# Another beginning for a windowed channel-attention kernel: how its first chunk is prepared

## The edit

The one-hot table now lies on all 128 partitions in four quarters of 32 rows, in the buffer of the patches instead of `z`, and the taps are repeated four times. Eight build steps take the place of 16; each makes eight matmuls, two for each row quarter, into one of two halves of PSUM, and one ScalarE copy of 1,536 columns takes a step out. The edge rows of `z` are loaded on the queue of the images, after the last band of the first pair. The first chunk's mix alternates through four PSUM buffers; its pads are written before the variance, its patches are normalised in four steps of half a row of windows, and mix starts after two of them. ScalarE calls the square root once ahead of its use, and each consumer waits for the taps and the table separately. The new semaphores' declarations are left out here.

```diff
 TAP_ROWS = 32
-PX = 4
+PX = 2
+TILES = P // TAP_ROWS
+BUILDS = HW // (PX * TILES)
 def units():
-    order = [("build", n) for n in range(HW // PX)] + [("mean", 0), ("var", 0)]
-    order += [("mix", 0, g) for g in range(COLS)] + [("dw", 0, v) for v in range(3 * HALF // SPLIT)]
+    order = [("mean", 0), ("var", 0)]
+    order += [("dw", 0, v) for v in range(3 * HALF // SPLIT)]
     for i in range(STEPS):
...
-        hot_b = z[0:TAP_ROWS].rearrange("p c w -> p (c w)")[:, 0:HW * K].rearrange("p (x k) -> p x k", k=K)
+        hot_b = patches[:].rearrange("p b w k -> p (b w k)")[:, 0:BUILDS * PX * K].rearrange("p (x k) -> p x k", k=K)
         loaded = qkv[:].rearrange("p a k w c -> p (a k w c)").rearrange("p (r w) -> p r w", w=W)
         first = [loaded[:, n * BAND:(n + 1) * BAND] for n in range(6)] + [staged[:, n] for n in range(2)]
-        work = [psum("work0", [P, 2, 512]), psum("work1", [P, 2, 512])]
-        pair_ps = psum("pair_ps", [P, 2, 512])
+        unit_ps = psum("unit_ps", [P, 4, 512])
+        rest_ps = psum("rest_ps", [P, 4, 512])
+        banks = [unit_ps, rest_ps]
+        work = [unit_ps[:, 0:2], unit_ps[:, 2:4]]
+        quarter = [half[:, 2 * m:2 * m + 2] for half in banks for m in range(2)]
+        pair_ps = rest_ps[:, 0:2]
         turn_ps, proj_ps = pair_ps[:, 0], pair_ps[:, 1]
-        score_ps = psum("score_ps", [P, 2, 512])
+        score_ps = rest_ps[:, 2:4]
         gate_ps = score_ps[:, :, BATCH * C:]
         x_in = [sem(f"x_in{n}") for n in range(BANDS)]
         consts_in = sem("consts_in")
         taps_in = sem("taps_in")
+        hot_in = sem("hot_in")
         edges_in = sem("edges_in")
...
+        def evacuate_first(engine, copy, g):
+
+            engine.wait_ge(first_full[g % 4], g // 4 + 1)
+            copy(z[0:NPATCH, :, 4 * g:4 * g + 4].rearrange("p c (b t) -> p c b t", t=2),
+                 quarter[g % 4][0:NPATCH, :, 0:2 * QKV].rearrange("p t (b c) -> p c b t", b=2)
+                 ).then_inc(first_free[g % 4], 1)
+
         def evacuate_mix(engine, copy, n, g):
...
                 sp.dma_start(first[n], halves[0, :, n * BAND:(n + 1) * BAND, :]).then_inc(x_in[n], 16)
+            sp.wait_ge(x_in[BANDS - 1], 16)
+            sp.dma_start(z[NPATCH:K].rearrange("p c w -> p (c w)"), edges[0]).then_inc(edges_in, 16)
             prefill(0)
...
         def _(act):
-            act.dma_start(tap_w[0:TAP_ROWS], taps).then_inc(taps_in, 16)
-            act.dma_start(hot_b, hot).then_inc(taps_in, 16)
+            act.dma_start(tap_w[:], taps).then_inc(taps_in, 16)
+            act.dma_start(hot_b, hot).then_inc(hot_in, 16)
             act.dma_start(consts[:], weights).then_inc(consts_in, 16)
-            act.dma_start(z[NPATCH:K].rearrange("p c w -> p (c w)"), edges[0]).then_inc(edges_in, 16)
             def copy(to, of):
                 return nc.scalar.activation(to, of, ACT.Copy)
-            def evacuate_build(n):
-
-                unit = ("build", n)
-                wait_full(act, unit)
-                copy(dw[0:K, :, n * PX:(n + 1) * PX].rearrange("p c (a x) -> p a x c", a=2),
-                     work[buffer(unit)][0:K, :, 0:2 * QKV].rearrange("p a (x c) -> p a x c", x=2)
-                     ).then_inc(free[buffer(unit)], 1)
+            def evacuate_build(m):
+
+                act.wait_ge(built, m + 1)
+                px = PX * TILES
+                copy(dw[0:K, :, m * px:(m + 1) * px].rearrange("p c (r x) -> p c r x", x=PX),
+                     banks[m % 2][0:K, :, 0:PX * QKV].rearrange("p r (x c) -> p c r x", x=PX)).then_inc(dw_ready, 1)
...
-            for n in range(HW // PX):
-                evacuate_build(n)
+            for m in range(BUILDS):
+                evacuate_build(m)
+            act.wait_ge(zeroed, 1)
+            nc.scalar.activation(small[:, 6:7], zeros[:, 0:1], ACT.Sqrt)
             act.wait_ge(x_in[0], 16)
             act.wait_ge(x_in[1], 16)
             copy(T[:, 1:, 1:1 + W], loaded[:, 0:BAND + 1]).then_inc(first_copied, 1)
             deviation(0)
-            act.wait_ge(zeroed, 1)
             for g in range(0, COLS, 2):
-                evacuate_mix(act, copy, 0, g)
+                evacuate_first(act, copy, g)
             for v in range(0, 6, 2):
...
                     dve.wait_ge(first_copied, 1)
+                    dve.wait_ge(built, BUILDS)
                 if band == 0:
                     pad(T[:, :, 0:W + 2:W + 1], pair)
                     pad(T[:, 0:1, :], pair)
                 if band == BANDS - 1:
                     pad(T[:, BAND + 1:, :], pair)
-                if n:
+                if n == 1:
+                    dve.wait_ge(first_full[3], COLS // 4)
+                if n > 1:
                     wait_full(dve, ("mix", n - 1, COLS - 1))
-            def normalise(n, b):
+            def normalise(n, b, at=0, size=COLS):
                 pair = n // BANDS
-                rows = T[:, b * WS:b * WS + PATCH, :]
+                rows = T[:, b * WS:b * WS + PATCH, at * WS:]
                 line = rows.ap[1][0]
-                windows = bass.AP(rows.tensor, rows.offset, [rows.ap[0], [WS, COLS], [line, PATCH], [1, PATCH]])
-                last = nc.vector.tensor_scalar(patches[:, b].rearrange("p w (r c) -> p w r c", r=PATCH), windows,
-                                               norm[:, pair, 0:1], norm[:, pair, 1:2], ALU.subtract, ALU.mult)
+                windows = bass.AP(rows.tensor, rows.offset, [rows.ap[0], [WS, size], [line, PATCH], [1, PATCH]])
+                last = nc.vector.tensor_scalar(patches[:, b, at:at + size].rearrange("p w (r c) -> p w r c", r=PATCH),
+                                               windows, norm[:, pair, 0:1], norm[:, pair, 1:2], ALU.subtract, ALU.mult)
                 if b == 1:
-                    last.then_inc(patches_ready, 1)
+                    last.then_inc(patches_ready if at + size == COLS else half_ready, 1)
...
-            dve.wait_ge(taps_in, 16 * 2)
-            wide = tap_w[0:TAP_ROWS]
+            dve.wait_ge(taps_in, 16)
+            wide = tap_w
             nc.vector.tensor_tensor(wide[:, 0], wide[:, 0], wide[:, 1], ALU.mult).then_inc(taps_ready, 1)
...
             centre(0)
+            pads(0)
             variance(0)
             normaliser(0)
-            pads(0)
-            normalise(0, 0)
-            normalise(0, 1)
+            for at in (0, COLS // 2):
+                for b in range(2):
+                    normalise(0, b, at, COLS // 2)
             for g in range(1, COLS, 2):
-                evacuate_mix(dve, copy, 0, g)
+                evacuate_first(dve, copy, g)
             pads(1)
...
-            def build_dw(n):
-
-                unit = ("build", n)
-                to = take(unit)
-                for m in range(PX):
-                    last = nc.tensor.matmul(to[0:K, m // 2, m % 2 * QKV:(m % 2 + 1) * QKV], hot_b[:, n * PX + m, :],
-                                            tap_w[0:TAP_ROWS, 0], start=True, stop=True)
-                last.then_inc(full[buffer(unit)], 1)
+            def build_dw(m):
+
+                if m > 1:
+                    pe.wait_ge(dw_ready, m - 1)
+                for x in range(PX):
+                    for r in range(TILES):
+                        rows = slice(r * TAP_ROWS, (r + 1) * TAP_ROWS)
+                        last = nc.tensor.matmul(banks[m % 2][0:K, r, x * QKV:(x + 1) * QKV],
+                                                hot_b[rows, m * PX + x, :], tap_w[rows, 0], start=True, stop=True)
+                last.then_inc(built, 1)
...
                     pe.wait_ge(patches_ready, n + 1)
+                mix_group(to, g).then_inc(full[buffer(unit)], 1)
+
+            def mix_group(to, g):
+
                 for b in range(2):
...
                             start=True, stop=True)
-                last.then_inc(full[buffer(unit)], 1)
+                return last
+
+            def mix_first(g):
+
+                if g >= 4:
+                    pe.wait_ge(first_free[g % 4], g // 4)
+                if g == 0:
+                    pe.wait_ge(half_ready, 1)
+                    wait_free(pe, ("mean", 0))
+                    wait_free(pe, ("var", 0))
+                if g == COLS // 2:
+                    pe.wait_ge(patches_ready, 1)
+                mix_group(quarter[g % 4], g).then_inc(first_full[g % 4], 1)
             def depthwise(n, v):
                 unit = ("dw", n, v)
                 to = take(unit)
-                if v == 0:
-                    wait_free(pe, ("build", HW // PX - 2))
-                    wait_free(pe, ("build", HW // PX - 1))
+                if v == 0 and n == 0:
+                    for m in range(4):
+                        pe.wait_ge(first_free[m], COLS // 4)
+                if v == 0 and n:
                     wait_free(pe, ("mix", n, COLS - 2))
                     wait_free(pe, ("mix", n, COLS - 1))
+                if v == 0:
                     pe.wait_ge(edges_in, 16 * (1 + sum(n >= m for m in EDGE_CHUNKS)))
...
```

(20 more changed lines are left out.)

## The computation

```python
def layer(x, w_qkv, b_qkv, w_dw, b_dw, temperature, w_mlp, b_mlp, w_proj, b_proj):
    # x: (4, 64, 128, 128) f32; heads 4, windows of 8 x 8 pixels
    y = group_norm(x, groups=32)                     # over 2 channels and the image
    qkv = einsum('bchw,oc->bohw', y, w_qkv) + b_qkv  # 64 -> 192 channels
    qkv = depthwise_conv3x3(qkv, w_dw) + b_dw        # zero padding of 1
    q, k, v = windows(qkv)                           # each (n, head, 16, 64)
    attn = softmax(einsum('nhcx,nhdx->nhcd', q, k) * temperature)
    out = einsum('nhcd,nhdx->nhcx', attn, v)
    gate = gelu(einsum('nhcx,yx->nhcy', v, w_mlp) + b_mlp)
    out = unwindow(out * gate)
    return x + einsum('bchw,oc->bohw', out, w_proj) + b_proj
```

## The kernel as it stood

| what | value |
|---|---|
| time, median of 3 (lowest to highest) | 717.61 us (716.95 to 725.25) |
| the profiled execution's own time | 714.53 us |
| its span in the profile | 712.7 us |
| PE (TensorE matmul) busy | 652.1 us, 91% |
| DVE (VectorE) busy | 511.4 us, 72% |
| ACT (ScalarE) busy | 494.7 us, 69% |
| chain of work that ended last, PE's share | 87% |

### Its profile

How to read it: one execution, slowest core, us unless ns; L and a number is a source line. 1 busy time by engine, 2 the same in 40 slices (tenths; PEclk the granted TensorE clock), 3 DMA queues, 4 the chain that set the end, 5 groups by cost and what they waited for, 6 DMA issues and landing times.

```text
span 712.7 us, 32309 instructions
## 1 busy us (share of the span) xinstructions
PE 652.1 (91%) x14984; PEld 571.6 (80%) x14984; DVE 511.4 (72%) x788; ACT 494.7 (69%) x637; POOL 0.3 (0%) x5
## 2 busy tenths in 40 slices
PE   3995879999999999997999999999999999999964
PEld 2994768888888989796888979798988888888943
DVE  3533458878887988875686868776768778686785
ACT  1554277868787777777597877778787778687822
POOL 0000000000000000000000000000000000000000
PEclk9999999999999999999899999999999999999985
DMA  9833061443516061607126170505041313213022
GB/s 263 296 136 96 3 114 34 145 133 92 186 51 228 19 231 48 198 5 133 69 31 177 21 185 5 186 4 186 5 139 52 127 62 88 99 21 120 4 76 45
DMA packets 28772, 73.24 MB, mean 103 GB/s; under 512 B 9719, under 2 KB 16247, under 8 KB 23575
## 3 DMA queue, kind: packets, MB, share of 16 engines
q1 hardware_dynamic: 28380, 69.31, 33.3%
q10 hardware_dynamic: 258, 1.87, 1.3%
HBM read 54.40 MB, written 16.78 MB: 100 GB/s over the span
## 4 chain that ended last, share of the span: by engine, by line
PE 87%; ACT 4%; DVE 4%; issue 2%; DMA 1%; ACTq 0%; DVEq 0%
PE work L639 26%; PE work L619 25%; PE pair_ps L726 9%; PE work L590 6%; PE pair_ps L717 6%; PE score_ps L677 5%; PE score_ps L693 5%; PE pair_ps L703 4%; ACT z L290 2%; DMA z<-in_hot 1%; DVE z L380 1%; ACT scores L306 0%; DVE scores L495 0%; DVE total L491 0%; DVE probs_t L502 0%
## 5 line engine op out<-in xcount | busy, mean ns | idle before, releaser
L290 ACT ACTIVATE z<-work 100x768 f32<-100x768 f32 x248 | 188.1, 808 | 71.9 <-PE work L619 71.9
L619 PE MATMUL work<-consts,patches 64*100 64x192 f32 x2048 | 203.1, 339 | 13.2 <-DVE patches L447 6.5
L639 PE MATMUL work<-z,dw 109*64 109x64 f32 x6144 | 192.9, 223 | 1.3 <-DVE z L380 1.3
L639 PEld LDWEIGHTS work<-z,dw 109*64 109x64 f32 x6144 | 184.4, 138 | 8.7 <-issue 6.6
L619 PEld LDWEIGHTS work<-consts,patches 64*100 64x100 f32 x2048 | 159.2, 165 | 33.1 <-issue 11.5
L290 ACT ACTIVATE qkv<-work 128x1024 f32<-128x1024 f32 x78 | 79.1, 1014 | 30.2 <-PE work L639 30.1
L470 DVE TENSOR_TENSOR scores<-score_ps,consts 128x512 f32<-128x512 f32 x64 | 44.1, 689 | 52.8 <-PE score_ps L677 52.7
L462 DVE TENSOR_TENSOR gate<-pair_ps,gate 128x512 f32<-128x512 f32 x64 | 44.1, 689 | 47.4 <-PE pair_ps L717 45.4
L726 PE MATMUL pair_ps<-gate,consts 128*128 128x256 f32 x256 | 75.9, 421 | 1.0 <-DVE gate L462 1.0
L312 ACT ACTIVATE v_t<-pair_ps 128x512 f32<-128x512 f32 x64 | 38.2, 597 | 42.8 <-PE pair_ps L703 41.0
L306 ACT ACTIVATE scores<-scores 128x512 f32<-128x512 f32 x64 | 40.4, 632 | 31.0 <-DVE scores L477 29.3
(11 more groups left out here) (45 smaller groups left out, 572.9 us busy)
## 6 DMA issues: line engine op xcount, KB each, us to landing
staged<-in_x SPq DMA_DIRECT2D x18, 1024.0 KB, 4.8
out_y<-staged SPq DMA_DIRECT2D x15, 1024.0 KB, 5.7
T<-in_x SPq DMA_DIRECT2D x12, 1152.0 KB, 7.5
seen<-in_x SPq DMA_DIRECT2D x32, 256.0 KB, 3.3
qkv<-in_x SPq DMA_DIRECT2D x6, 1024.0 KB, 24.6
T<-in_x SPq DMA_DIRECT2D x3, 1088.0 KB, 6.4
z<-in_edges SPq DMA_DIRECT2D x5, 288.0 KB
out_y<-staged SPq DMA_DIRECT2D x4, 256.0 KB, 3.0
```

The lines of the kernel that those rows point to most:

```text
L290: return nc.scalar.activation(to, of, ACT.Copy)
L619: last = nc.tensor.matmul(to[0:NPATCH, t, b * QKV:(b + 1) * QKV], patches[image, b, g], w1[image], start=True, stop=True)
L639: last = nc.tensor.matmul(to[h * HW:(h + 1) * HW, m // 8, m % 8 * NW:(m % 8 + 1) * NW], dw[0:K, c, :], z[0:K, c, :], start=True, stop=True)
```

## Forecast, written ahead of the run

TensorE was taken to bound the steady part, with the change acting on the first 80 us. Mix starting 22.5 us earlier plus 2.5 us gained in mix made 25 us, so 692 us, range 684 to 702 us.

## Measured

The edit saved 3.8% of the run time.

| | before | after |
|---|---|---|
| time, median (lowest to highest) | 718.37 us (716.95 to 725.25) | 692.48 us (691.40 to 693.73) |
| ratio, 95% interval | | 0.9622 (0.9557 to 0.9687) |
| profiled execution, its span | 714.53 us, 712.7 us | 693.09 us, 691.3 us |
| last statistics end | 40.2 us | 30.7 us |
| mix of chunk 0 starts | 62.0 us | 36.5 us |

The kernel is 25.9 us faster. In the profiles the beginning gives 29.4 us and the stretch behind it takes 8.1 us back; the profiled execution of before was a short one of its kind, so the spans differ by 21.4 us only. Ratios leave out executions at a lower granted clock, of which the runs told here had one (728.91 us at 0.83, with 16 instructions more in the build).

A forecast was written before the change was run, and what follows sets the result against it.

The forecast's parts named there:

- This step of the prediction: Beginning: the build, 12.14 to 53.4 us, should end near 30 us, off the path, so 12 us of waiting go.
- How long the build takes now: Build on four row quarters: 80 to 150 ns a record, 10 to 19 us in all.
- When the images are in: Image loading: edge rows loaded last give back about 7 us; the statistics end near 34 us.
- From the statistics to mix: Aggregation, mean, variance, root and two half-patch steps take about 5.5 us; mix starts near 39.5 instead of 61.99 us.
- Mix with four buffers: First chunk's mix, 18.5 us before: four buffers hide the copies, first 32 records stay slow; 2.5 us gained.
- the first sentence: Steady part: TensorE bounds the kernel there, and the change leaves that alone.
- The strongest way to the other side: Build: row quarters do not overlap, it still ends at 53 us, some 5 us gained, 712 us; within 2% 0.08, slower 0.02.

## Review

### Why the time came out where it was forecast

**Main cause.** The build of the depthwise matrices left the path. On one row quarter its 128 matmul records took 41.3 us and ended at 53.4 us, and the mean and variance matmuls stood behind it in TensorE's order while the statistics had been ready since 40.2 us. In four row quarters the last copy of the build ends at 23.9 us. With the build alone put back the kernel took 717.56 us, 1.0006 (0.9965 to 1.0046) of the time before; with the whole change it took 692.48 us. Of the 29.4 us by which the first attention matmul comes earlier, 25.9 went with the build (63.9 us with the short one, 89.9 with the long one), while the stretch behind it was the same in both (627.4 and 627.5 us). This step of the prediction held.

**How long the build takes now.** The forecast was 10 to 19 us from 80 to 150 ns a record. The build takes 12.5 us (11.3 to 23.9), but TensorE does not set it: 16 records take 1.6 us at first and 0.92 us later, and the eight ScalarE copies of 1.47 us do. The prediction did not price them; they fit because a copy of 1,536 columns in the new order takes what one of 768 took before. The quarters do overlap: 16 records on one quarter took 5.2 us (322 ns each), on four quarters 1.63 us at first, 3.2 times less. The Trainium skill (TensorEngine Tiling (Array Packing), Key Properties) says that different tiles can load weights and multiply in parallel; by these numbers the trace agrees. The 0.92 us of the later steps are 5.6 times less, more than four quarters side by side give. The rest goes with a second speed of TensorE, which mix shows in the changed kernel (2.88 us for its first 16 records, 1.30 for later ones) and which the build on one quarter never reached; no run parts the two.

**When the images are in.** The forecast gave 7 us to loading the edge rows last. Loading them first again, in the changed kernel, costs 7.5 us at the end of the statistics, 6.8 us at the first attention matmul and 5.6 us of the time (698.07 against 692.48). Spreading the one-hot table over 128 partitions gave 2 us more (30.7 instead of 32.65 us with the table on 32 partitions and the long build), which was not counted; the statistics end at 30.7 us and not at 34 (before: 40.2, which the prediction read as 41.2). Neither can be worth anything while the mean and variance matmuls stand behind a build that ends at 53 us. With the edge rows first, the DMA engines were 0.43 busy and moved 36 GB/s from 15 to 20 us, against 1.01 and 421 with them last. By the Trainium skill (DMA: Bandwidth & Descriptors, Why a DMA increments its semaphore by 16 and not by 1) a transfer of nine rows goes to nine of the 16 DMA engines at most. A share of 0.43 is below nine sixteenths and agrees; which of the engines moved data is not in the profile.

**From the statistics to mix.** 5.5 us were forecast, 5.8 measured. Mix started at 36.5 us, 3 us ahead of the forecast 39.5.

**Mix with four buffers.** 2.5 us were forecast; mix took 14.6 us instead of 18.5, and 14.9 with the build alone put back. The first 32 records were slow again (5.4 us), as forecast, and the others take 1.3 us for 16 with the copies hidden.

**The step that failed** is the first sentence, that the change leaves the steady part alone. The beginning gave 29.4 us where 25 were summed, and the steady part took 8.1 us back; the two misses partly cancelled, so that the time lies as near to the 692 us of the forecast as it does is in part luck. In the steady part TensorE stops in the middle of a group, for 3.2 and for 5.0 us in two neighbouring chunks (and for 0.9 us in the third), where the kernel before stopped in one of these chunks, for 2.8 us; behind the long stops the granted clock falls to 0.50 (1.2 GHz) for a while, and 16 records of mix take 2.81 us instead of 1.48. Between chunks six of the edge rows are reloaded five times, 288 KB each. Without these reloads (later chunks then keep the edges of the first) no stop over 0.6 us is left in either kernel, they take 678.94 and 708.23 us, and the 9.0 us that the changed kernel loses between the first store and the fifteenth shrink to 0.1. With four matmuls repeated in the build, 16 instructions ahead of everything, the first of the two stops moves from record 25 to record 17, the second vanishes, and the stretch behind the first attention matmul falls from 627.4 to 618.4 us. In each kernel that stops, the stops over 0.7 us lie whole multiples of 256 recorded TensorE instructions apart. So TensorE waits there for the next block of its own instructions, held up behind a slow reload, and where the blocks' borders fall helps to decide how often. The change moved those borders by chance: the kernel before stopped after record 22 of the group in which the changed one stops after record 25. The Trainium skill (Runtime: NRT & Kernel Launch, Instruction fetch mechanics) has instructions come in 16 KiB blocks of 256 through a DMA queue, and calls the cost of a border mostly hidden. The packets of 0.02 MB and the multiples of 256 in the trace agree with the first. With the second the kernels without reloads agree (no stop over 0.6 us), while beside a reload a border cost 5.0 us, and the measurement decides. The moment at which a block is asked for is not in the trace, so why the second stop vanished with 16 instructions more, and why the kernel before has none there, is argued from the order of events and not shown.

**The strongest way to the other side**, quarters that do not overlap, was priced at 712 us, 5 us under the time before. With the build alone put back, the beginning gave 3.5 of these 5 us (first attention matmul at 89.9 instead of 93.4 us): mix was shorter, but the table load and the copy of the first band stand on the path behind a late build. The time shows none of it (717.56 us beside 715.65), as the same stops made the stretch behind it 627.5 us instead of 619.3.

### What to carry to other kernels

Ask of a part of a beginning what it is worth alone and what together: loading the edge rows late was worth 6.8 us at the first attention matmul with the short build, while with the long build in place all the other parts together were worth 3.5 us there and nothing in the time. Look in a steady part for stops between two matmuls that no semaphore parts, and see what the DMA engines do then; a transfer to few partitions can hold up the instructions themselves. Where such stops exist, a change in the number of instructions can move the time by some microseconds, up to 9 us here, so compare stage by stage before a gain or a loss is put down to the change.

### What the runs showed of the hardware beside that

- A load of 432 KB to nine partitions held the DMA engines near 36 GB/s for about 7 us, and the bands of images beside it stood still.
- TensorE idled from 22.2 to 31.9 us; its granted clock fell to 0.50 (1.2 GHz) near 25 us and was back near 42 us, behind the first 32 records of mix. The first 16 of them took 2.88 us, later ones 1.30. In the kernel before, the first 32 took 5.56 us while the column read 1.00, and the first change that its trace records is a rise at 68.0 us, just behind them. So ahead of its first recorded change the column does not tell the level; the records do.
- ScalarE's copy into `dw` took 1.47 us for 768 columns, written 64 elements apart, and 1.47 us for 1,536 columns, written in runs of eight. No run took the order of writing by itself.
